# New orders of the steps in the first attention stage and in the middle stage, with the wavelet's work in smaller pieces

## What was changed

In the attention stage: GpSimd's `analyse` of the next group but one is done at the last image of a group, one turn sooner than before (that of the second group before the first turn); `analyse` and `rebuild` are each cut into five pieces, `tok_0` to `tok_4`, which stand at five places of the turn with other steps of GpSimd between them. The 13 sums on VectorE are spread over two turns. The load of the next image group (`tokin`) is issued two turns sooner. The list of steps has a new order; the last score step of an image (`p1_7`) moves a turn later and the projection `v` a turn later. In the middle stage the list has a new order too. Counted by the turn in which image i is handled, `A1`, `root0`, `h2`, `SC` and `root1` come one turn sooner; `h2b`, `root3`, `h3`, `D`, `rk`, `R` and `scatter` come one turn later; the others stay in their turn but change places. There is one turn more. The arithmetic is the same.

```diff
--- before.py
+++ after.py
@@ -328,18 +328,18 @@
         def head(k, j):
             return 8 * (j // 2) + 2 * k + j % 2
 
-        STEPS = [("weights", "o"), ("shift_1", "t"), ("tsum", "n2"), ("av_3", "p"),
-                 ("p2_0", "t"), ("p1_0", "n"), ("ld", "n2"), ("rk", "o"), ("tsm", "n2"), ("rows", "o"), ("q", "f"), ("qlo", "f"), ("ot_1", "p"),
-                 ("texp", "n2"), ("sw_1", "t"), ("p1_1", "n"),
-                 ("p2_1", "t"), ("k", "f"), ("stq", "f"), ("otv_1", "p"), ("p1_2", "n"), ("klo", "f"),
-                 ("p2_2", "t"), ("aT", "p"), ("tprd_0", "n2"), ("p1_3", "n"),
-                 ("p2_3", "t"), ("shift_0", "n"), ("out", "p"), ("av_0", "t"), ("res", "p"), ("tgate", "n2"), ("stk", "f"), ("p1_4", "n"),
-                 ("tprd_1", "n2"),
-                 ("p2_4", "t"), ("sw_0", "n"), ("av_1", "t"),
-                 ("p2_5", "t"), ("tprd_2", "n2"), ("nrm", "p"), ("p1_5", "n"), ("tprd_3", "n2"), ("tok", "n2"), ("tprd_4", "n2"), ("v", "f"),
-                 ("ot_0", "t"), ("hT", "p"),
-                 ("p2_6", "t"), ("tokin", "n2"), ("p1_6", "n"), ("av_2", "t"), ("tprd_5", "n2"), ("tprd_6", "n2"), ("xb", "n2"),
-                 ("p2_7", "t"), ("otv_0", "t"), ("p1_7", "n"), ("lg", "p"), ("xT", "n2"), ("route", "p")]
+        STEPS = [("weights", "o"),
+                 ("p2_0", "t"), ("p1_7", "t"), ("av_3", "p"), ("shift_1", "t"), ("q", "f"), ("rk", "o"), ("tsum", "n2"), ("rows", "o"),
+                 ("p2_1", "t"), ("tsm", "n2"), ("ot_1", "p"), ("texp", "n2"), ("p1_0", "n"), ("sw_1", "t"), ("tgate", "n2"),
+                 ("p2_2", "t"), ("av_0", "t"), ("qlo", "f"), ("stq", "f"), ("p1_1", "n"), ("tprd_0", "n2"), ("k", "f"), ("otv_1", "p"), ("p1_2", "n"),
+                 ("aT", "p"), ("klo", "f"), ("tprd_1", "n2"),
+                 ("p2_3", "t"), ("p1_3", "n"), ("tprd_2", "n2"), ("out", "p"), ("tok_0", "n2"), ("shift_0", "n"), ("tok_1", "n2"),
+                 ("p2_4", "t"), ("res", "p"), ("av_1", "t"), ("ld", "n2"), ("p1_4", "n"), ("sw_0", "n"), ("nrm", "p"), ("stk", "f"),
+                 ("p2_5", "t"), ("v", "n"),
+                 ("p2_6", "t"), ("tok_2", "n2"), ("tok_3", "n2"), ("p1_5", "n"), ("ot_0", "t"), ("otv_0", "t"), ("hT", "p"), ("av_2", "t"),
+                 ("tokin", "n2"), ("tprd_3", "n2"), ("tprd_4", "n2"),
+                 ("p2_7", "t"), ("p1_6", "n"), ("tprd_5", "n2"), ("xT", "n2"), ("tok_4", "n2"), ("xb", "n2"), ("lg", "p"), ("tprd_6", "n2"),
+                 ("route", "p")]
 
         AHEAD = {"n2": 0, "f": -1, "n": -2, "t": -3, "p": -4, "o": -5}
 
@@ -384,7 +384,7 @@
             rec_out(0)
 
             def tokin(i):
-                if i % IPG == 3 and 2 <= i // IPG + 2 < GROUPS:
+                if i % IPG == 1 and i // IPG + 2 < GROUPS:
                     image_in(i // IPG + 2)
                 if i % IPG == 3 and i // IPG + 1 < GROUPS:
                     rec_out(i // IPG + 1)
@@ -500,55 +500,100 @@
             c.link(nc.gpsimd.tensor_tensor(rec[:].rearrange("p r (w two) -> p r w two", two=2)[:, :, :, 1], split[:, 0], split[:, 1], ALU.subtract))
             pool.sem_inc(q["rec_ok"], 1)
 
-            def analyse(g):
-                pool.wait_ge(q["img_in"], 16 * (g + 1))
-                pool.wait_ge(q["rec_ok"], g + 1)
-                src = image[:]
-                for l in (1, 2, 3):
-                    r, w = HIGH[l - 1], WIDE[l]
-                    pair = src.rearrange("p r (w two) -> p r w two", two=2)
-                    lo, hi = split[:, 0, 0:r, 0:w], split[:, 1, 0:r, 0:w]
-                    c.run(nc.gpsimd.tensor_tensor(lo, pair[:, :, :, 0], pair[:, :, :, 1], ALU.add))
-                    c.link(nc.gpsimd.tensor_tensor(hi, pair[:, :, :, 0], pair[:, :, :, 1], ALU.subtract))
-                    lo2 = lo.rearrange("p (r two) w -> p r two w", two=2)
-                    hi2 = hi.rearrange("p (r two) w -> p r two w", two=2)
-                    c.run(nc.gpsimd.tensor_tensor(low[l][:], lo2[:, :, 0], lo2[:, :, 1], ALU.add))
-                    c.run(nc.gpsimd.tensor_tensor(fine[l][:, 0], lo2[:, :, 0], lo2[:, :, 1], ALU.subtract))
-                    c.run(nc.gpsimd.tensor_tensor(fine[l][:, 1], hi2[:, :, 0], hi2[:, :, 1], ALU.add))
-                    c.link(nc.gpsimd.tensor_tensor(fine[l][:, 2], hi2[:, :, 0], hi2[:, :, 1], ALU.subtract))
-                    src = low[l][:]
-                pool.sem_inc(q["ana_ok"], 1)
-
-            def rebuild(g):
-                pool.wait_ge(q["gate_ok"], g + 1)
-                pool.wait_ge(q["rec_out"], 16 * g)
-                if g == 1:
-                    for u in range(2):
-                        pool.wait_ge(x_in[u], 32)
-                c.run(nc.gpsimd.tensor_scalar(back[3][:], low[3][:], gate[:, 0:1], None, ALU.mult))
-                for l in (3, 2, 1):
-                    r, w = HIGH[l], WIDE[l]
-                    for i in range(3):
-                        scaled(l, i)
-                    pool.wait_ge(c.sem, c.n)
-                    lo = split[:, 0, 0:2 * r, 0:w].rearrange("p (r two) w -> p r two w", two=2)
-                    hi = split[:, 1, 0:2 * r, 0:w].rearrange("p (r two) w -> p r two w", two=2)
-                    c.run(nc.gpsimd.tensor_tensor(lo[:, :, 0], back[l][:], fine[l][:, 0], ALU.add))
-                    c.run(nc.gpsimd.tensor_tensor(lo[:, :, 1], back[l][:], fine[l][:, 0], ALU.subtract))
-                    c.run(nc.gpsimd.tensor_tensor(hi[:, :, 0], fine[l][:, 1], fine[l][:, 2], ALU.add))
-                    c.link(nc.gpsimd.tensor_tensor(hi[:, :, 1], fine[l][:, 1], fine[l][:, 2], ALU.subtract))
-                    dst = (back[l - 1] if l > 1 else rec)[:].rearrange("p r (w two) -> p r w two", two=2)
-                    lo, hi = split[:, 0, 0:2 * r, 0:w], split[:, 1, 0:2 * r, 0:w]
-                    c.run(nc.gpsimd.tensor_tensor(dst[:, :, :, 0], lo, hi, ALU.add))
-                    c.link(nc.gpsimd.tensor_tensor(dst[:, :, :, 1], lo, hi, ALU.subtract))
-                pool.sem_inc(q["rec_ok"], 1)
-
-            def tok(i):
-                if i // IPG + 1 < GROUPS:
-                    if i % IPG == 0:
-                        analyse(i // IPG + 1)
-                    if i % IPG == 2:
-                        rebuild(i // IPG + 1)
+            def halves(l):
+                r, w = HIGH[l - 1], WIDE[l]
+                lo, hi = split[:, 0, 0:r, 0:w], split[:, 1, 0:r, 0:w]
+                return lo, hi, *(v.rearrange("p (r two) w -> p r two w", two=2) for v in (lo, hi))
+
+            def columns(l):
+                lo, hi, _, _ = halves(l)
+                pair = (image if l == 1 else low[l - 1])[:].rearrange("p r (w two) -> p r w two", two=2)
+                c.run(nc.gpsimd.tensor_tensor(lo, pair[:, :, :, 0], pair[:, :, :, 1], ALU.add))
+                c.run(nc.gpsimd.tensor_tensor(hi, pair[:, :, :, 0], pair[:, :, :, 1], ALU.subtract))
+
+            def rows_lo(l):
+                _, _, lo2, _ = halves(l)
+                c.run(nc.gpsimd.tensor_tensor(low[l][:], lo2[:, :, 0], lo2[:, :, 1], ALU.add))
+                c.run(nc.gpsimd.tensor_tensor(fine[l][:, 0], lo2[:, :, 0], lo2[:, :, 1], ALU.subtract))
+
+            def rows_hi(l):
+                _, _, _, hi2 = halves(l)
+                c.run(nc.gpsimd.tensor_tensor(fine[l][:, 1], hi2[:, :, 0], hi2[:, :, 1], ALU.add))
+                c.run(nc.gpsimd.tensor_tensor(fine[l][:, 2], hi2[:, :, 0], hi2[:, :, 1], ALU.subtract))
+
+            def made():
+                pool.wait_ge(c.sem, c.n)
+
+            def analyse(g, piece):
+                if piece == 0:
+                    pool.wait_ge(q["img_in"], 16 * (g + 1))
+                    pool.wait_ge(q["rec_ok"], g + 1)
+                    columns(1)
+                if piece == 1:
+                    made()
+                    rows_lo(1)
+                if piece == 2:
+                    rows_hi(1)
+                if piece > 2:
+                    l = piece - 1
+                    made()
+                    columns(l)
+                    made()
+                    rows_lo(l)
+                    rows_hi(l)
+                if piece == 4:
+                    made()
+                    pool.sem_inc(q["ana_ok"], 1)
+
+            def all_scaled(l):
+                for n in range(3):
+                    scaled(l, n)
+
+            def rows_back(l):
+                made()
+                _, _, lo2, hi2 = halves(l)
+                c.run(nc.gpsimd.tensor_tensor(lo2[:, :, 0], back[l][:], fine[l][:, 0], ALU.add))
+                c.run(nc.gpsimd.tensor_tensor(lo2[:, :, 1], back[l][:], fine[l][:, 0], ALU.subtract))
+                c.run(nc.gpsimd.tensor_tensor(hi2[:, :, 0], fine[l][:, 1], fine[l][:, 2], ALU.add))
+                c.run(nc.gpsimd.tensor_tensor(hi2[:, :, 1], fine[l][:, 1], fine[l][:, 2], ALU.subtract))
+
+            def columns_back(l):
+                made()
+                lo, hi, _, _ = halves(l)
+                dst = (back[l - 1] if l > 1 else rec)[:].rearrange("p r (w two) -> p r w two", two=2)
```

(77 more changed lines are left out.)

## The program it belongs to

```python
def _L0_tok_ref(x, Wa, ba, Wd1, bd1, Wd2, bd2, Wd3, bd3):      # wavelet
    for _ in range(LEVEL):                                      # LEVEL = 3
        cur, h, v, d = _dwt2(cur)
        details.append((h, v, d))
    aw = _sigmoid(cur.reshape(B, -1) @ Wa + ba)
    rec = cur * aw[:, :, None]
    for (h, v, d), (Wd, bd) in zip(reversed(details), det_params):
        flat = jnp.stack([h, v, d], axis=1).reshape(B, -1)
        w = jax.nn.softmax(flat @ Wd + bd, axis=-1)
        rec = _idwt2(rec, h * w[:, 0, None, None], v * w[:, 1, None, None], d * w[:, 2, None, None])
    return rec

def _L1_attn_ref(x, ...):                                       # "middle"
    attn_out = quantum_circuit(xh).reshape(B, T, C)             # cumprod(cos(v)) over 16 columns
    x1 = layer_norm(x + attn_out, gamma1, beta1)
    q = quantum_circuit(x1[..., :nq])
    h = jnp.einsum('btq,fq->btf', q, w1) + b1
    ffn_out = jnp.einsum('btf,cf->btc', jax.nn.relu(h), w2) + b2
    return layer_norm(x1 + ffn_out, gamma2, beta2)

h = _L0_tok_ref(...)
h = _layernorm(h + _L0_attn_ref(h, ...))
h = _layernorm(h + _L0_ffn_ref(h, ...))
h = _layernorm(h + _L1_attn_ref(h, ...))
h = _layernorm(h + _L1_ffn_ref(h, ...))
```

## Where the time went without the edit

| | before |
|---|---|
| median of 3 runs | 1489.39 us (1488.09 to 1491.39) |
| profiled execution | 1496.9 us |
| its span | 1495.2 us |
| mean granted TensorE clock | 0.889 |
| TensorE matmul busy | 1268.4 us, 85% |
| VectorE busy | 941.1 us, 63% |
| ScalarE busy | 529.3 us, 35% |
| GpSimd busy | 696.5 us, 47% |

### One profiled run, no edit

The page is one execution under the profiler, slowest core; times in us unless marked ns, Lnnn a source line. Parts: engine busy times, 40 slices in busy tenths (PEclk is TensorE's granted clock), DMA queues, the critical chain, the costliest instruction groups (busy, mean ns, idle before and its releaser), DMA issues.

```text
span 1495.2 us, 23635 instructions
## 1 busy us (share of the span) xinstructions
PE 1268.4 (85%) x6856; PEld 902.0 (60%) x6856; DVE 941.1 (63%) x2759; ACT 529.3 (35%) x999; POOL 696.5 (47%) x912
## 2 busy tenths in 40 slices
PE   1379889888998679999999288888886799999997
PEld 0246656566676346666666266666665476676675
DVE  6668977976887455555555567777774444444443
ACT  1135445454665312222222355555552111111111
POOL 6564284372321344454444345555553445445443
PEclk9579798898999779999999677777777799999999
DMA  6566585375765414212211322311000741010000
GB/s 172 77 82 126 93 132 92 69 107 130 151 146 118 173 59 110 65 61 66 64 66 35 127 85 99 99 61 63 31 15 18 243 148 32 29 34 30 24 20 13
DMA packets 88715, 125.80 MB, mean 84 GB/s; under 512 B 17728, under 2 KB 71630, under 8 KB 87632
## 3 DMA queue, kind: packets, MB, share of 16 engines
q1 hardware_dynamic: 68800, 84.61, 25.6%
q0 software_dynamic: 16416, 38.46, 8.2%
q10 hardware_dynamic: 3376, 1.22, 0.4%
HBM read 70.71 MB, written 31.01 MB: 68 GB/s over the span
## 4 chain that ended last, share of the span: by engine, by line
PE 57%; DVE 20%; POOL 11%; issue 6%; ACT 2%; DMA 2%; SPq 1%; DVEq 0%; another core or an unknown queue 0%; POOLq 0%; ACTq 0%
PE ebank L1970 9%; PE ebank L1981 9%; PE ebank L1207 8%; PE ebank L1219 8%; PE bank L636 3%; DVE top_a_a L1009 3%; DVE product_a L894 2%; PE ebank L1991 2%; PE av_bank L692 2%; PE ebank L1229 2%; POOL rows_d L1466 2%; POOL rstd_m_m L1442 2%; PE s_bank L659 2%; PE mbank L1527 2%; PE s_bank L680 2%
## 5 line engine op out<-in xcount | busy, mean ns | idle before, releaser
L1009 DVE TENSOR_REDUCE top_a_a<-s_bank 128x4 f32<-128x1024 f32 x128 | 155.8, 1217 | 42.5 <-PE s_bank L659 39.2
L1970 PE MATMUL ebank<-w,exT 128*128 x312 | 142.5, 600 | 0.7 <-issue 0.7
L1981 PE MATMUL ebank<-w,ehT 128*128 x624 | 141.2, 379 | 0.9 <-ACT ehT L2024 0.9
L1527 PE MATMUL mbank<-w2T_m,fhT_m 128*128 128x256 f32 x512 | 141.6, 439 | 0.0
L838 ACT ACTIVATE prob_a<-s_bank 128x1024 f32<-128x1024 f32 x128 | 130.9, 1023 | 29.7 <-PE s_bank L680 19.9
L570 POOL DMA_INDIRECT rows_d<-h_a,row_i_a x64 | 63.6, 993 | 163.5 <-DVE row_i_a L1094 148.5
L1207 PE MATMUL ebank<-w,exT 128*128 x284 | 135.7, 601 | 0.6 <-ACT exT L1254 0.6
L1219 PE MATMUL ebank<-w,ehT 128*128 x568 | 134.5, 380 | 0.8 <-ACT ehT L1260 0.8
L1527 PEld LDWEIGHTS mbank<-w2T_m,fhT_m 128*128 128x128 f32 x512 | 118.0, 231 | 22.7
L1164 POOL DMA_INDIRECT ex<-rows_d,tile_row x71 | 72.3, 1018 | 124.7 <-DVE ey L1292 109.5
L1981 PEld LDWEIGHTS ebank<-w,ehT 128*128 128x128 f32 x624 | 115.6, 190 | 15.7 <-issue 1.6
(11 more groups left out here) (350 smaller groups left out, 2665.2 us busy)
## 6 DMA issues: line engine op xcount, KB each, us to landing
w<-in_L_ffn_W SPq DMA_DIRECT2D x16, 1024.0 KB, 9.7
qs_a<-parts_q_a SPq DMA_DIRECT2D x96, 128.0 KB
ks_a<-parts_k_a SPq DMA_DIRECT2D x96, 128.0 KB
w<-in_L_ffn_w SPq DMA_DIRECT2D x16, 512.0 KB, 6.2
image_a<-in_x SPq DMA_DIRECT2D x4, 1024.0 KB, 8.5
ya_m<-y_d SPq DMA_DIRECT2D x16, 256.0 KB, 2.8
yb_m<-y_d SPq DMA_DIRECT2D x16, 256.0 KB, 3.1
b<-in_L_ffn_b SPq DMA_DIRECT2D x8, 512.0 KB, 8.8
```

What stands on the lines that cost most here:

```text
L1009: nc.vector.tensor_reduce(top[:, j].rearrange("p g t -> p (g t)"), s1_bank[:].rearrange("p g (t s) -> p (g t) s", t=TPI), axis=AX, op=ALU. ...
L1527: last = nc.tensor.matmul(b[:, t * D:(t + 1) * D], hT[:, f, t * P:(t + 1) * P], w2T[:, f, :], start=False, stop=f == FC - 1)
L1970: last = nc.tensor.matmul(bank[1 + n % 2][:], xT[j % 2][:, ch, :], w[:, bass.ds(e, 1), at:at + 512].rearrange("p a f -> p (a f)"), start=c ...
L1981: last = nc.tensor.matmul(bank[4 + j % 2][:, 0:D], hT[j % 2][:, f, :], w[:, bass.ds(e, 1), at:at + D].rearrange("p a d -> p (a d)"), start ...
```

## Timing with the edit

Faster: a run takes 1.7% less time than it did.

| | before | after |
|---|---|---|
| median | 1488.79 us (4 runs, 1488.09 to 1491.39) | 1462.77 us (4 runs, 1462.47 to 1469.06) |
| span of the profiled execution | 1495.2 us | 1467.1 us |
| mean granted TensorE clock | 0.889 | 0.907 |
| ahead of the middle: its first `A1` at | 838.3 us | 835.5 us |
| middle: first `A1` to last pick | 319.9 us | 294.8 us |

The ratio is 0.9829, with a 95% interval of 0.9811 to 0.9847: 26 us faster. The two traces put 25.1 us of their difference of 28.1 into the middle stage; everything ahead of it (attention, wavelet, first experts) takes 2.8 us less. The middle's filling (first `A1` to the first copy of `qT`) takes 22.1 us in both, and its emptying (last copy of `qT` to the last pick) 28.8 and 28.7 us; in three other executions with the new list the emptying took 28.7, 30.3 and 30.3 us.

A forecast was written before the change was run, and what follows sets the result against it. Attention's wavelet turns were held by VectorE, GpSimd's unbroken steps and the falling clock, the middle by TensorE's loop through VectorE's pick. Sum: 1489.4 - 22 - 22 + 4 = 1449 us; predicted 1450, between 1422 and 1482.

The forecast's parts named there:

- the two large terms: Attention: 2 us on eleven turns, 22 us; middle stage: 1.5 us on 15 images, 22 us.
- 22 less 4: Middle stage: 22 us gained over 15 images, less perhaps 4 us for the extra turn.
- The step on the middle's mechanism: Middle: chain closes on TensorE through VectorE's pick; pick a turn later takes about 1.2 us out of the loop.
- The 1.5 us an image: Middle stage: gain taken per image of about 18.3 us, on 15 images, 22 us.
- The clock: Middle: second product's first half takes 5.88 us, its second 3.45; shorter waits may give part of 2.4 us back.
- The 4 us for an extra turn: Middle stage: the one added turn costs perhaps 4 us, a quarter of an image's 18 us.
- The 22 us for attention: Attention's turns with wavelet work: from about 29 us to near 27, 2 us on eleven turns.
- GpSimd's cut into pieces: Attention: GpSimd's work in pieces, together with halved VectorE sums, brings turns with wavelet work near 27 us.
- The strongest way to the other side: Middle's loop through VectorE at 19.5 us an image, attention gaining nothing: 1509 us; slower by over 0.2% had chance 0.10.

## Review

### Why the direction was right, and which steps of the sum failed

- **The direction and the time.** 1450 us was forecast, within 1422 to 1482; 1462.8 was measured, 26 us faster instead of 39. The middle gave more than its share of the forecast (25 us for 22 less 4), attention some 2 us instead of 22, too little to be told from nothing. That the time fell inside the range is owed in part to the range's width, since one of the two large terms all but failed and the mechanism of the other was wrong.

- **The main cause: VectorE's wait for x1 is gone from the middle stage.** Before, an image took 18.30 us, and VectorE, busy 14.5 of them, waited 2.6 us between `SC` (its cumulative products and their variance) and `XQ` (its first step on the normalised x1), for GpSimd's root and ScalarE's normalisation. With the new order an image takes 16.54 us and that wait isn't there. The middle's new list alone, with the attention stage of before, took 1467.1 us against 1490.8, nearly the whole gain. With only `SC` and its root put back just ahead of `x1` in the new list, the wait returned with 2.6 us an image, another of 1.1 us came with it, and the kernel took 1517.6 us. The gain of 1.76 us is the 2.6 us less what VectorE's other times grew: busy time from 14.5 to 15.2 us an image, and other waits of 0.2 us, with 0.1 us less of gaps. Of the 0.7 us more of busy time, 0.6 are three small instructions that run beside GpSimd's: two of them averaged 1.23 and 0.69 us instead of 0.17 and 0.18, and a third fell from 1.15 to 0.19.

- **The step on the middle's mechanism was wrong, though its size was near.** The prediction said that the chain closes on TensorE through VectorE's pick, and that the pick a turn later would free 1.2 us. It took a wait on TensorE (0.8 us an image on its matmul row, for the pick) for the only bound, and overlooked the 2.6 us on VectorE. With the pick, `h3` and the scatter a turn later and the rest of the old list left, the kernel took 1508.3 us against 1487.6: the 2.6 us at `XQ` were still there, 1.4 us an image of other waits on VectorE came with that list, and nothing was gained. The pick's place is needed all the same: with the pick put back into the turn of the logits (`T`) in the new list, an image took 18.8 us and the kernel 1500.1 us, since VectorE then waited for the logits and TensorE for the pick, some 1.5 us each. Both loops, VectorE's and TensorE's, had to be shortened. The new list with one half undone lost the gain both times; no list with the upper half alone was found that has no other fault, so what that half gives by itself stays open.

- **The 1.5 us an image were in size a little low** (1.76 measured, 25 us over the stage instead of 22).

- **The clock was named as a possible help and gave next to none.** TensorE's granted clock in the middle is 0.78 before and 0.81 after, so both levels, 1.2 and 2.4 GHz, are still in an image: between 900 and 1070 us the first 16 matmuls of the second product took 4.6 to 6.1 us before and 4.5 to 5.9 after, and the other 16 took 3.62 in both.

- **The 4 us for an extra turn failed.** Filling takes 22.1 us before and after, and emptying 28.8 and 28.7; in three other executions with the new list the emptying took 28.7, 30.3 and 30.3. So one turn more costs between nothing and 1.5 us: filling and emptying are chains of one image's steps, and not whole turns.

- **The 22 us for attention failed, by what was left out.** The turns with wavelet work did get shorter, from 117.1 to 109.2 us for four: 2 us a turn, as forecast, and 19 us over the first eight intervals between images. But two losses that the prediction hadn't looked for take it back. First, the start: the second group's sums now stand partly in turn 0, where VectorE waits 10.9 us for GpSimd's splitting ahead of the low parts of q and k of the first image. The first score matmul starts at 82.2 us instead of 73.1, and the first image's residual sum (`res`) comes 13.6 us later, at 142.9. With these sums alone put back into turn 1 the score matmuls start at 72.9 us, that sum comes at 131.3 us, and the ratio to the kernel before is 0.9786 instead of 0.9829, 6 us. Second, the turns without wavelet: four take 91.0 us in each of three executions with the new order, where they took 88.9 in the profile before and 87.3 in each of seven other executions with the attention stage of before. TensorE's clock is 1.00 in all of them, and in the new ones TensorE is all but never idle (89.87 of 91.10 us). The traces place nearly all of the 0.9 us a turn: in the old order the four-matmul groups of the two score products stand in pairs, and in the new one ten of a turn's sixteen stand alone between other products, where a group takes 0.43 us instead of 0.34 until the next begins, 0.9 us for ten. No run changed only that.

- **GpSimd's cut into pieces was given a part of attention's gain, without proof.** With all pieces run at one place the kernel took 1469.6 us (1464.9 to 1474.5), not clearly different from 1462.8 to 1469.1. The cycle with wavelet work was 3 us longer, but executions of an unchanged attention stage differ by as much: eight of them had such a cycle between 111.6 and 117.1 us. The eight intervals with wavelet work took 219.0 us against 214.2, and 227.6 to 233.2 in the old order, so most of the gain there doesn't hang on the cut.

- **The strongest way to the other side was VectorE's loop at 19.5 us an image.** It did not come with the change, yet four orders tried here ended at 18.8 to 20.6 us and two at over 22: the risk was real, and it lay in the exact place of each step.

### What to carry to other kernels

In a software pipeline list every engine's waits over one turn before naming the engine that bounds it: an engine with 79% busy time and one repeated wait can be the bound, and a wait of another engine on it doesn't by itself make that other one the bound. Then put the step that needs another engine's answer a turn after the one that asks, with work between, and move along with it whatever holds its buffers. Look apart at the first turn: a step moved ahead for the steady part may have to wait there, and all behind it on its engine waits too.

### What the runs showed of the hardware that was not expected

**Small instructions of VectorE beside GpSimd.** Two small instructions of VectorE are stretched here while GpSimd runs an addition and a product over 512 columns. Timelines of VectorE (first fence) and GpSimd (second), kernel after:

```profile
948.09 1.28 DVE L1860 CAST idx_f_m<-where_m 128x2 f32<-128x2 uint32 x1
949.40 1.20 DVE L1861 TENSOR_TENSOR both_m<-iota,idx_f_m 128x16 bf16<-128x16 f32 x1
```

```profile
948.08 1.26 POOL L1512 TENSOR_TENSOR h2b_m<-h_m,a_beta_m 128x512 f32<-128x512 f32 x1
949.30 1.26 POOL L1505 TENSOR_TENSOR x1g_m<-x__m,a_gamma_m 128x512 f32<-128x512 f32 x1
```

Each ends with the GpSimd instruction beside it. Before, the same two took 0.17 and 0.18 us, and it was the second instruction of `XQ` that took 1.15 us instead of 0.19, beside GpSimd's same product (942.19 to 943.47 us). The new order moved the collision and made it larger: over ten images the conversion averaged 1.23 us and the comparison 0.69, so that the collision costs VectorE some 0.6 us an image more than before, an estimate from these means. The Trainium skill, "SBUF — State Buffer", section "SBUF: two separate sides", says that VectorE and GpSimd share one pair of ports as an exclusive lock, held for a whole instruction, with the other blocked until its end; it names VectorE instructions with two inputs from SBUF, or in a mode with two ports, as those concerned. These rows agree with it for the comparison and for the second instruction of `XQ`, which have two such inputs. That the conversion, with one input, runs in such a mode is not shown here.

**A group of score matmuls alone or in a pair.** Timelines of TensorE in a turn without wavelet work, clock 1.00: kernel after (first fence), and the kernel with only the middle's new list, whose attention stage is that of before (second).

```profile
358.36 0.50 PE L704 MATMUL s_bank<-ks_a,qs_a 48*128 48x256 f32 x4
358.80 0.39 PE L712 MATMUL bank<-ident,shift_a 128*16 128x128 f32 x2
359.11 0.51 PE L725 MATMUL s_bank<-qs_a,ks_a 50*128 50x256 f32 x4
359.55 1.99 PE L690 MATMUL bank<-wT_v_a,xT_a 128*128 128x256 f32 x8
```

```profile
363.96 0.50 PE L680 MATMUL s_bank<-qs_a,ks_a 50*128 50x256 f32 x4
364.29 0.40 PE L659 MATMUL s_bank<-ks_a,qs_a 48*128 48x256 f32 x4
364.63 1.99 PE L645 MATMUL bank<-wT_v_a,xT_a 128*128 128x256 f32 x8
```

Alone, a group of four takes 0.44 us until the next product begins; in a pair it takes 0.33 and 0.34. Over four such turns of the kernel after, 32 groups alone took 0.43 us on average, and groups in pairs 0.34 after and 0.35 in the other kernel. Why a lone group is longer is not shown here.
